# Setup of a feed-forward phase: weights loaded in two parts, constant rows made later, first h normalised ahead

## The edit

The load of the weights is split: `tern1` is put ahead of the second `x1` load, `tern2` behind it, each with a semaphore of its own, and in every iteration the load of shift and scale now stands ahead of that of `x1`. TensorE waits for `tern1` alone before the bias products. The constant products move from there to behind the last up product of batch 0. VectorE normalises the first h ahead of the bias row, and makes the constant rows at the start of iteration 1. The spread-out vectors lie in the other buffer of u, so the gelu of batch 1 waits for the constant products.

```diff
--- before.py
+++ after.py
@@ -908,7 +908,7 @@
     ln2_g, ln2_b, b2_all = sb("ln2_g", [P, KH]), sb("ln2_b", [P, KH]), sb("b2_all", [P, C])
     gain2 = sb("gain2", [P, KH])
     bias_l = sb("bias_l", [P, KC, 2])
-    shift_l, gain_l = (u[0][:, i, :].rearrange("p (c j) -> p c j", j=P) for i in range(2))
+    shift_l, gain_l = (u[1][:, i, :].rearrange("p (c j) -> p c j", j=P) for i in range(2))
     const_row, mean_row = sb("const_row", [P, C]), sb("mean_row", [P, C])
     up_ps = [pb(f"up_ps{i}", 2 * 512) for i in range(2)]
     ut_ps = [pb(f"ut_ps{i}", T) for i in range(2)]
@@ -930,8 +930,9 @@
         sem("f_" + n) for n in ("xt", "hhi_ok", "hlo_ok", "up", "gelu", "usq_ok", "urs_ok", "ut", "uhi_ok", "ulo_ok",
                                 "down", "mean_ok", "y_ok", "out_ok"))
     uve_ok, pow_ok = sem("f_uve_ok"), sem("f_pow_ok")
-    const_in, tern_in, chain, factors_ok, const_ps_ok, const_ok = (
-        sem("f_" + n) for n in ("const_in", "tern_in", "chain", "factors", "const_ps", "const"))
+    const_in, chain, factors_ok, const_ps_ok, const_ok, bias_ps_ok, bias_ok = (
+        sem("f_" + n) for n in ("const_in", "chain", "factors", "const_ps", "const", "bias_ps", "bias"))
+    tern_in = [sem(f"f_tern_in{i}") for i in range(2)]
 
     x1_d = io["x1"].rearrange("b (t p) c -> b p t c", p=P)
     out_d = io["out"].rearrange("b (t p) c -> b p t c", p=P)
@@ -954,24 +955,26 @@
                 sp.dma_start(b1_two[:, :], io["b1"].partition_broadcast(2)).then_inc(const_in, 16)
                 sp.dma_start(b2_all[:, :], io["b2"].partition_broadcast(P)).then_inc(const_in, 16)
 
-            def ternary_weights():
-                sp.dma_start(tern1[:, :].bitcast(F32), io["tern"][:, 0:KC * HID]).then_inc(tern_in, 16)
-                sp.dma_start(tern2[:, :].bitcast(F32), io["tern"][:, KC * HID:]).then_inc(tern_in, 16)
+            def ternary_weights(i):
+                weights, cols = ((tern1, slice(0, KC * HID)), (tern2, slice(KC * HID, KC * HID + KH * C)))[i]
+                sp.dma_start(weights[:, :].bitcast(F32), io["tern"][:, cols]).then_inc(tern_in[i], 16)
 
             for b in BATCHES:
-                n = b + 5
-                if there(n):
-                    wait(sp, xh_ok, n - 2)
-                    sp.dma_start(x1[n % 3][:, :, :], x1_d[n]).then_inc(x1_in[n % 3], 16)
                 n = b + 4
                 if there(n):
                     wait(sp, h0_ok, n - 1)
                     sp.dma_start(shift_scale[n % 2][:, :, :],
                                  mod_rows[n, 3 * C:5 * C].rearrange("(a c) -> a c", a=2).partition_broadcast(P)).then_inc(ss_in[n % 2], 16)
+                if b == -4:
+                    ternary_weights(0)
+                n = b + 5
+                if there(n):
+                    wait(sp, xh_ok, n - 2)
+                    sp.dma_start(x1[n % 3][:, :, :], x1_d[n]).then_inc(x1_in[n % 3], 16)
                 if b == -5:
                     small_constants()
                 if b == -4:
-                    ternary_weights()
+                    ternary_weights(1)
                 n = b - 3
                 if there(n):
                     sp.wait_ge(out_ok, NT * (n + 1))
@@ -1075,6 +1078,8 @@
             def gelu(n, t):
                 act.wait_ge(up_ok, NT * n + t + 1)
                 if t == 0:
+                    if n == 1:
+                        act.wait_ge(const_ps_ok, 1)
                     wait(act, ut_ok, KH * (n - 1))
                     wait(act, y_ok, NT * (n - 3))
                 act.activation(u[n % 2][:, t, :], up_ps[t % 2][:, :], ACT.Gelu, scale=inv_scale[:, 0:1],
@@ -1125,14 +1130,17 @@
                 link(dve.tensor_scalar(ones[:, :], ident[:, :], 0.0, 1.0, ALU.mult, ALU.add))
                 link(dve.tensor_scalar(minus_row1[:, :], ident[0:2, 1:2], -1.0, None, ALU.mult))
 
-            def constants():
-                dve.wait_ge(const_ps_ok, 1)
+            def bias_row():
+                dve.wait_ge(bias_ps_ok, 1)
                 link(dve.scalar_tensor_tensor(out=b1_s[:, :], in0=b1_two[:, :], scalar=scale[0:2, 0:1],
                                               in1=up_ps[0][0:2, :], op0=ALU.mult, op1=ALU.add))
                 link(dve.tensor_copy(b1_hi[:, :], b1_s[:, :]))
                 link(dve.tensor_scalar(bias1[:, :], tern1[:, 0:HID].bitcast(F32), 0.0, None, ALU.mult))
                 dve.scalar_tensor_tensor(out=bias1[0:2, :], in0=b1_hi[:, :].bitcast(F32), scalar=minus_row1[:, 0:1],
-                                         in1=b1_s[:, :], op0=ALU.mult, op1=ALU.add)
+                                         in1=b1_s[:, :], op0=ALU.mult, op1=ALU.add).then_inc(bias_ok, 1)
+
+            def constant_rows():
+                dve.wait_ge(const_ps_ok, 1)
                 dve.scalar_tensor_tensor(out=const_row[:, :], in0=down_ps[:, 0:C], scalar=inv_scale[:, 1:2],
                                          in1=b2_all[:, :], op0=ALU.mult, op1=ALU.add)
                 dve.tensor_scalar(mean_row[:, :], down_ps[:, C:2 * C], -1.0 / HID, None, ALU.mult).then_inc(const_ok, 1)
@@ -1207,8 +1215,8 @@
                 for t in range(NT):
                     if (b, t) == (-3, 1):
                         factors()
-                    if (b, t) == (-2, 3):
-                        constants()
+                    if (b, t) == (1, 0):
+                        constant_rows()
                     n, last = before(b - 2, t)
                     if there(n):
                         take_mean(n, last)
@@ -1226,6 +1234,8 @@
                         rest_of_h(b + 1, t // 2)
                     if t == 3 and there(b + 2):
                         normalise_h(b + 2)
+                    if (b, t) == (-2, 3):
+                        bias_row()
                     if t == 3 and there(b + 4):
                         variance_eps(0, b + 4)
                     if t == 0 and there(b + 3):
@@ -1255,7 +1265,7 @@
                 if t == 0:
                     pe.wait_ge(hlo_ok, KC * (n + 1))
                     if n == 0:
-                        pe.wait_ge(const_ok, 1)
+                        pe.wait_ge(bias_ok, 1)
                 wait(pe, gelu_ok, NT * n + t - 1)
                 tok = slice(P * t, P * t + P)
                 for half in range(2):
@@ -1278,6 +1288,8 @@
             def down(n, t):
                 if t == 0:
                     pe.wait_ge(ulo_ok, KH * (n + 1))
+                    if n == 0:
+                        pe.wait_ge(const_ok, 1)
                 wait(pe, y_ok, NT * n + t)
                 tok = slice(P * t, P * t + P)
                 for c in range(KH):
@@ -1286,24 +1298,30 @@
                     ins = pe.matmul(down_ps[:, 0:C], u_hi[n % 2][:, c, tok], w, start=False, stop=(c == KH - 1))
                 ins.then_inc(down_ok, 1)
 
-            pe.wait_ge(tern_in, 16 * 2)
+            def constant_rows():
+                pe.wait_ge(tern_in[1], 16)
+                for i, factor in enumerate((shift_l, gain_l)):
+                    for c in range(KH):
+                        ins = pe.matmul(down_ps[:, C * i:C * i + C], factor[:, c, :], tern2[:, C * c:C * c + C].bitcast(F32),
+                                        start=(c == 0), stop=(c == KH - 1))
+                ins.then_inc(const_ps_ok, 1)
+
             pe.wait_ge(factors_ok, 1)
+            pe.wait_ge(tern_in[0], 16)
             for half in range(2):
                 for k in range(KC):
-                    pe.matmul(up_ps[0][0:2, 512 * half:512 * half + 512], bias_l[:, k, :],
-                              tern1[:, HID * k + 512 * half:HID * k + 512 * half + 512].bitcast(F32),
-                              start=(k == 0), stop=(k == KC - 1))
-            for i, factor in enumerate((shift_l, gain_l)):
-                for c in range(KH):
-                    ins = pe.matmul(down_ps[:, C * i:C * i + C], factor[:, c, :], tern2[:, C * c:C * c + C].bitcast(F32),
-                                    start=(c == 0), stop=(c == KH - 1))
-            ins.then_inc(const_ps_ok, 1)
+                    ins = pe.matmul(up_ps[0][0:2, 512 * half:512 * half + 512], bias_l[:, k, :],
+                                    tern1[:, HID * k + 512 * half:HID * k + 512 * half + 512].bitcast(F32),
+                                    start=(k == 0), stop=(k == KC - 1))
+            ins.then_inc(bias_ps_ok, 1)
             for b in BATCHES:
                 for t in range(NT):
                     if there(b - 1):
                         transpose_u(b - 1, 2 * t)
                     if there(b):
                         up(b, t)
+                    if (b, t) == (0, 3):
+                        constant_rows()
                     if there(b - 1):
                         transpose_u(b - 1, 2 * t + 1)
                     if t in (0, 2) and there(b + 1):
```

## The program it belongs to

```python
h = _layernorm(x, axis=-1) * (1 + cb) + sb              # cb, sb, gb: per batch, from c @ wmod
h = layer_norm(h, ln1_g, ln1_b)
h = jnp.einsum('bsd,hd->bsh', h, ternary_quant(w1)) + b1     # 256 -> 1024
h = jax.nn.gelu(h, approximate=False)
h = layer_norm(h, ln2_g, ln2_b)
out = jnp.einsum('bsh,dh->bsd', h, ternary_quant(w2)) + b2   # 1024 -> 256
x = x + gb * out
```

## Baseline

| | before |
|---|---|
| time, median of 3 runs (lowest to highest) | 2400.75 us (2398.83 to 2402.91) |
| profiled execution: its own time, its span | 2400.67 us, 2398.9 us |
| TensorE matmul busy (PE) | 2271.4 us, 95% of the span |
| VectorE busy (DVE) | 1701.1 us, 71% |
| ScalarE busy (ACT) | 1634.5 us, 68% |
| GpSimd busy (POOL) | 863.8 us, 36% |
| mean granted TensorE clock | 0.981 of full speed |

### One profiled run, no edit

One profiled execution on the slowest core, in us unless ns is written; L12 is line 12 of the kernel. 1 busy time (PEld: TensorE's weight loads), 2 busy tenths in 40 slices (PEclk: granted clock), 3 DMA queues, 4 the chain that ended last, 5 costly groups with the idle time before them and its releaser, 6 DMA issues. The chain is left out here.

```text
span 2398.9 us, 59847 instructions
## 1 busy us (share of the span) xinstructions
PE 2271.4 (95%) x23622; PEld 1652.4 (69%) x23622; DVE 1701.1 (71%) x4089; ACT 1634.5 (68%) x2958; POOL 863.8 (36%) x1013
## 2 busy tenths in 40 slices
PE   4999999999999999999999999994899999999997
PEld 3566666666666666666666666662699999999996
DVE  5677777777777777777777777763777777777764
ACT  3566676667666666667666766661788888888873
POOL 2222232223222322223222322222566666666643
PEclk8799999999999999999999999997899999999999
DMA  6223422333233322332233323213233233333221
GB/s 238 92 78 107 135 85 84 110 123 98 84 107 107 118 84 83 110 130 92 84 110 120 102 84 102 98 52 116 82 94 91 91 94 97 97 91 90 69 60 47
DMA packets 184395, 235.93 MB, mean 98 GB/s; under 512 B 19859, under 2 KB 127891, under 8 KB 183861
## 3 DMA queue, kind: packets, MB, share of 16 engines
q1 hardware_dynamic: 174916, 227.64, 29.0%
q0 software_dynamic: 9200, 4.47, 0.8%
HBM read 92.33 MB, written 35.85 MB: 53 GB/s over the span
## 5 line engine op out<-in xcount | busy, mean ns | idle before, releaser
L431 ACT ACTIVATE probs<-ex_bank 128x512 f32<-128x512 f32 x1280 | 701.2, 595 | 356.1 <-PE ex_bank L695 352.1
L667 PE MATMUL mx_bank<-k_st,q_st 63*128 63x256 f32 (+2 forms) x2048 | 587.8, 375 | 15.9 <-DVE row_max L552 13.8
L682 PE MATMUL ex_bank<-q_st,k_st 64*128 64x256 f32 (+2 forms) x2048 | 577.0, 371 | 16.0 <-ACT probs L431 15.2
L667 PEld LDWEIGHTS mx_bank<-k_st,q_st 63*128 63x128 f32 x2048 | 308.9, 188 | 181.1 <-issue 57.7
L318 POOL DMA_DIRECT2D q_st<-neg_max x256 | 141.1, 554 | 746.7 <-PE ex_bank L695 633.0
L552 DVE TENSOR_REDUCE row_max<-mx_bank 128x1 f32<-128x512 f32 x512 | 331.3, 684 | 83.9 <-PE mx_bank L695 82.2
L788 PE MATMUL pv_bank<-probs,v_ones 128*32 128x512 f32 (+3 forms) x4096 | 328.5, 439 | 0.3 <-ACT probs L431 0.3
L1187 DVE SCALAR_TENSOR_TENSOR f_ulo<-ut_ps,gain,f_uhi 128x512 fp32r<-128x512 f32 x256 | 192.2, 751 | 192.5 <-ACT f_uhi L1056 192.4
L682 PEld LDWEIGHTS ex_bank<-q_st,k_st 64*128 64x128 f32 x2048 | 300.0, 186 | 41.4 <-ACT probs L431 35.1
L555 DVE TENSOR_REDUCE row_max<-mx_bank 128x1 f32<-128x384 f32 x512 | 280.7, 548 | 0.0
L695 PE MATMUL mx_bank<-masks 64*128 64x64 bf16 (+1 forms) x3584 | 279.0, 197 | 0.0
(11 more groups left out here) (156 smaller groups left out, 4950.0 us busy)
## 6 DMA issues: line engine op xcount, KB each, us to landing
q_st<-dense_q_hi SPq DMA_DIRECT2D x128, 256.0 KB, 2.5
k_st<-dense_k_hi SPq DMA_DIRECT2D x128, 256.0 KB, 3.2
x<-in_x SPq DMA_DIRECT2D x32, 512.0 KB, 5.5
q_st<-dense_q_lo SPq DMA_DIRECT2D x64, 256.0 KB, 2.5
k_st<-dense_k_lo SPq DMA_DIRECT2D x64, 256.0 KB, 3.3
res<-in_x SPq DMA_DIRECT2D x32, 512.0 KB, 4.1
x_rows<-res SPq DMA_DIRECT2D x32, 512.0 KB, 4.5
f_x<-x_rows SPq DMA_DIRECT2D x32, 512.0 KB, 3.7
```

Source lines behind the costliest of these rows:

```text
L431: act.activation(probs[g % 2][:, u, :], ex_bank[u % 2][:, :], ACT.Exp).then_inc(exp_ok, 1)
L667: pe.matmul(bank[:, at:at + keys], q_st[q][rows, pair, P * block_:P * block_ + P], k_st[q][rows, pair, 0:keys], start=(half == 0), stop=False)
L682: pe.matmul(bank[:, at:at + T - first], k_st[q][rows, pair, P * keys:P * keys + P], q_st[q][rows, pair, first:T], start=(half == 0), stop= ...
```

## A guess before measuring

TensorE was taken to bound the feed-forward phase's long run, so only an earlier full run counts: 9.5 - 4.5 + 1.1 = about 6 us, giving 2394.5 us, between 2390.8 and 2398.2 us.

## Measured

Run time stayed within half a per cent, down by 0.16%.

| | before | after |
|---|---|---|
| median (lowest to highest), 14 runs each | 2400.16 us (2396.46 to 2402.91) | 2396.65 us (2391.96 to 2399.27) |
| ratio, 95% interval | | 0.9984 [0.9977, 0.9992] |
| profiled execution: span | 2398.9 us | 2394.3 us |
| granted TensorE clock, mean | 0.981 | 0.983 |

What follows compares the result with a forecast made beforehand.

Steps and rivals of the forecast that it cites:

- The sum: Whole kernel: 9.5 us won before the first up product, 4.5 given back, 1.1 regained, about 6 us faster.
- first term: Setup up to the first up product: VectorE free near 1670.5 instead of 1680.0, about 9.5 us won.
- the normalisation falls into that idle time: Setup on VectorE: normalising the first h (1.36 us) moves into its 9.12 us of idle time, at about 1664.8.
- The given-back part: Behind batch 0's last up product: moved constant products take 7.12 us, less a 2.62 us gelu wait; about 4.5 us lost.
- The clock: Up products behind the filled gap: about ten at 0.23 us less each, at most 2.3 us, half counted, 1.1 us.
- the earlier weights: Setup loads: even if the first weight lands no earlier than both did, the bias products end at 1666.82.
- The counter-case: Moved products at the low clock cost about 14.2 us, 11.6 beyond the gap; about 2403 us; chance of slower 0.04.

## Looking back

### Why the prediction was right in direction and too large in size

**What the gain is.** The forecast said that the change takes the constant products (7.12 us of TensorE) out of VectorE's wait before the first up product. This is the main cause of the measured gain, and it was shown alone: with nothing changed but the bias row waiting for the bias products only, and the constant rows made an iteration later, VectorE's wait of 9.12 us fell to 1.59 us and the feed-forward phase took 746.87 us, from its first instruction to the end, against 752.66 us before. The whole change reached 749.63 us, 3.03 us less than before; whole runs gave 0.9984 [0.9977, 0.9992], about 3.8 us less (3.5 us by the medians, 2396.65 against 2400.16 us). The other parts together took nearly half of the gain back.

**The sum.** The forecast added up 9.5 us won at the first up product, 4.5 us given back behind batch 0 and 1.1 us regained there by a higher clock, about 6 us. Counted from the phase's first instruction these were 6.4, 3.5 and 0.1 us, 3.0 us in all. So the measured 2396.65 us lies within the forecast's range (2390.8 to 2398.2 us), although the sum was twice too large. Its first term is also off by its own rows: bias products that end at 1666.82 and 3.95 us of bias operations give 1670.77, which is 9.2 us ahead of 1679.99 and not 9.5 us.

**The step that failed: "the normalisation falls into that idle time".** The forecast put VectorE's normalisation of the first h, 1.36 us before, into the time in which VectorE waits for TensorE, and so at no cost to the bias row. The idle time was there, but GpSimd works in it. The four normalising operations took 4.87 us and the bias row started only behind them: two of them (1.81 and 2.50 us) ended within 0.15 us of the end of GpSimd's two passes over the next batch, the other two took 0.4 us each. So bias row and first h were done 6.26 us earlier than before, not 9.5 us. With GpSimd held until the normalisation was done, this took 1.35 us, and the bias row's cast and scaling waited instead (1.84 and 2.72 us against 0.68 and 0.69 us): row and h were done at 27.43 us after the phase's first instruction, against 27.49 us. So neither the wait nor its removal at one place decides, but that six short operations share the stretch with two passes of 2.34 us. With the bias row first they were done at 26.51 us, and the phase was 0.80 us shorter. The trace of before held the warning: a later normalisation of the same size took 4.13 us beside two GpSimd passes (1685.21 to 1687.56 and 1687.64 to 1690.01).

```profile
1686.67 4.13 DVE L1176 TENSOR_SCALAR f_h<-f_h,f_mv,f_rs 128x256 f32<-128x256 f32 x4
```

The Trainium skill, page "SBUF — State Buffer", section "Who interferes with whom", says that VectorE and GpSimd share a pair of ports to this memory, that one instruction holds it to its end while the other engine is blocked, and that casts and tensor_scalar operations of VectorE can need it. The trace agrees: the 1.81 us operation ended at 1665.17, behind the pass's end at 1665.02.

**The given-back part: forecast 4.5 us, measured 3.5 us at first.** The change was 6.41 us ahead at the first up product and 2.88 us ahead at the first transpose of u, since the moved products took 6.91 us there and filled the wait of 2.62 us for the gelu, which is 4.3 us and near the forecast. The missing 0.8 us are luck: the up products of batch 0 took 12.35 us instead of 13.11 us, as the granted clock rose after 3.2 us of them instead of 5.1 us or more, which the forecast did not reason with. Behind the bias products the moved products would have cost next to nothing: put back there alone, they took 7.17 us in TensorE's idle time, the first up product started 0.38 us later, the first transpose of u came 2.94 us earlier, and the phase took 747.68 us, 1.95 us less than with the whole change.

**The clock: forecast +1.1 us, measured +1.6 and then -1.6 us.** The forecast counted the up products that would run faster behind a filled wait, and they did (0.40 instead of 0.63 us each), which brought the lead to 4.52 us. But then the granted clock fell in iteration 2 instead: in its first up product a matmul took 0.63 us, and the stretch between the first two transposes of u took 4.38 us against 2.82 us before. The lead was 2.96 us from there on, and the 674 us that followed changed it by less than 0.1 us. The forecast took a low clock in one place as a cost of that place; in the traces it moved: low in iteration 2 in the three kernels with the products behind batch 0, in iteration 1 in the five without.

**What the forecast left out: the earlier weights.** The forecast let them count for nothing beside the split wait, and that nearly held: 0.43 us there. In the kernel before, the same loads alone shortened the phase by 3.80 us (whole runs 0.9989 [0.9980, 0.9998], 2.6 us), by the phase as much as the whole change or more, because VectorE's wait ended with a chain that began with the weights. Split and loads shorten one wait, by 6.22 us together; the split alone gets 5.79 of them, the loads alone 3.80.

**The counter-case** (moved products at the low clock, taken as twice their 7.12 us, slower than before) did not occur: the granted clock was 1.00 in that stretch and the products took 6.91 us.

What stays open: why the clock falls behind the 1.93 us wait of iteration 2 in the kernels whose clock was full through iteration 1, and not in the others; that filling the first wait is what moves the low stretch is read from one execution of each kernel and not shown by a run of its own. Each phase length is of one execution too. The whole times, with intervals of some 2 us to either side, agree with the phases, except that the kernel with GpSimd held back came out 3.1 to 7.2 us faster than before and its phase 2.99 us shorter; they don't order the versions by themselves.

### What to carry to other kernels

When a wait holds up a chain of setup, find which of its producers the first consumer really needs and split the wait there; leave the other producer where its engine is idle, rather than moving it to where that engine will soon be the limit. Before work is put into an engine's idle time, look at what its neighbours do in that time: a cast or tensor_scalar of VectorE of 0.4 to 0.7 us that met a GpSimd pass here ended only behind the pass. And where a long identical part runs ahead, count from a landmark behind it: here the start of the phase differed by 7 us between the traces, more than the whole effect.

### What the runs showed of the hardware

- A cast or a tensor_scalar of VectorE that takes 0.4 to 0.7 us alone lasted up to 2.72 us beside GpSimd's passes of 2.34 to 2.67 us over a 128x1024 fp32 tile. It also goes the other way: with the bias row first, GpSimd's second pass started at 1662.06 while VectorE's cast ran until 1662.53, and took 2.67 us instead of 2.34. An operation with one operand in the accumulator memory of TensorE (1.24 to 1.27 us) ran under such passes unslowed.
- TensorE was granted two levels here: in the changed kernel the granted clock was 0.50 from 1670 to 1680 us (1.2 GHz) and 1.00 from 1690 to 1700 us (2.4 GHz), and a 512-column matmul took 0.63 us at the one and 0.40 us at the other. With the constant products back in the setup it was at the low level after a wait of 3.42 us for the gelu (granted clock 0.69 over the 11 us around that wait); behind the wait of 1.93 us an iteration later it fell only in the kernels in which it had not fallen in iteration 1. The Trainium skill, page "TensorE: Matmul & The Clock Gate", "Part 1: The HAM clock gate", says that the clock is at the lower of two levels when the engine has been idle; the traces agree as to two levels (granted clock 0.50 and 1.00).
